# Front of image 0 on eight cores: score slots respread, values of the second image behind the last unit, softplus read from PSUM

## The edit

The plan of image 0's front: rough scores start at slot 12 (14 before), three in a slot (four where a projection of the second image stands in slots from 28 on), spread between the slot's matmuls, up to slot 73. Four of the second image's twelve Q/K projections stand ahead of the units, the other eight from slot 30 on; its four value groups stand in slots 80 to 83, behind the last unit (75). The clock keepers in the wait for the last denominators go from 38 to 6. The transposed copy of the source goes from ScalarE to VectorE. In softplus, ScalarE no longer copies the linear part out of PSUM: VectorE's clamp follows the matmul, ScalarE takes Exp and Ln tile by tile, and VectorE's last maximum reads the linear part from PSUM, which has three buffers instead of two; the products by VectorE follow tile by tile. SyncE's waits on events far behind are dropped.

```diff
-                p.norm = {0: 0, 12: 1}
-                p.project = {8 + n: n for n in range(12)} | {31 + n + n // 10: 12 + n for n in range(12)}
-                p.values = {20 + v: v for v in range(4)} | {44 + v: 4 + v for v in range(4)}
-                p.rough = {hs: [] for hs in range(14, 68)}
-                for i in range(2 * PAIRS * 32):
-                    hs = 14 + i // 2 if i < 20 else 24 + (i - 20) // 3 if i < 32 else 28 + (i - 32) // 4
-                    p.rough[hs].append((i // 32, i % 32))
-                p.max_rows = {29: 0, 41: 1, 48: 2, 54: 3, 62: 4, 70: 5}
-                p.unit = [30 + u for u in range(16 * PAIRS)]
+                p.norm = {0: 0, 9: 1}
+                p.project = {8 + n: n for n in range(12)} | {24 + n: 12 + n for n in range(4)}
+                p.project |= {30 + 2 * n: 16 + n for n in range(4)} | {51 + 2 * n: 20 + n for n in range(4)}
+                p.values = {20 + v: v for v in range(4)} | {80 + v: 4 + v for v in range(4)}
+                p.rough = {hs: [] for hs in range(120)}
+                i = 0
+                for hs in range(12, 76):
+                    for _ in range(min(4 if hs >= 28 and hs in p.project else 3, 2 * PAIRS * 32 - i)):
+                        p.rough[hs].append((i // 32, i % 32))
+                        i += 1
+                p.max_rows = {24: 0, 38: 1, 48: 2, 60: 3, 66: 4, 81: 5}
+                p.unit = [28 + u for u in range(16 * PAIRS)]
-                p.dt_apart, p.dt_clamp, p.dt_exp, p.dt_banks = 2, 3, 5, (0, 1)
+                p.dt_apart, p.dt_clamp, p.dt_exp, p.dt_banks = 2, 1, 2, (0, 2, 1)
+                p.dt_max = 4
-                p.turned_at, p.lowered_at, p.stores_at = (11, 12), (11, 12, 14, 15), (5, 11, 15, 18)
-                p.first_dt = 16
-                p.out_banks, p.low_banks = (3, 3, 0, 1), (0, 1, 2, 3)
-                p.first_half = [77, 81]
-                p.out = 86
+                p.turned_at, p.lowered_at, p.stores_at = (11, 12), (11, 12, 13, 15), (5, 11, 14, 18)
+                p.copied = 1
+                p.first_dt = 14
+                p.out_banks, p.low_banks = (6, 6, 0, 1), (0, 1, 2, 4)
+                p.first_half = [75, 79]
+                p.out = 84
...
+        def project_bank(n):
+            return bank(n % 3 if n < 12 else (4, 5, 4, 5)[n - 12] if n < 16 else 6)
+
+        def values_bank(v):
+            return bank(v % 3 if v < 4 else 4 + v % 2)
...
# TensorE, each slot
+                to_come = list(p.rough.get(hs, ()))
+                roughs(to_come[:1])
+                del to_come[:1]
                 if hs in p.project:
-                    project(p.project[hs])
+                    project(p.project[hs], to_come[:1])
+                    del to_come[:1]
                 if hs in p.values:
                     values(p.values[hs])
-                for pair, r in p.rough.get(hs, ())[:2]:
-                    rough(pair, r)
                 if hs in p.max_rows:
                     max_rows(p.max_rows[hs])
                 if hs in p.units:
                     scores(*p.units[hs])
-                for pair, r in p.rough.get(hs, ())[2:]:
-                    rough(pair, r)
+                roughs(to_come[:1])
                 if hs in p.summed:
                     head_sums(*p.summed[hs])
+                roughs(to_come[1:])
                 if p.whole and hs == p.out:
-                    pe.wait_ge(a_e, 96)
-                    keep_clock(38, bank(4))
+                    keep_clock(6, bank(7))
...
# steps_of(u): when a PSUM buffer of dt is free
-                    pe.wait_ge(m_cl, u + 1 - len(p.dt_banks))
+                    pe.wait_ge(m_dt if p.whole else m_cl, u + 1 - len(p.dt_banks))
...
# ScalarE: copies of max_rows two a slot, behind the exponentials; softplus
-                    if hs == p.dt_at[u] + 2:
+                    if not p.whole and hs == p.dt_at[u] + 2:
                         act.wait_ge(m_dtp, u + 1)
                         nc.scalar.activation(TT[:, u, :], dt_bank(p, u), ACT.Identity,
                                              bias=v_dtb[:, u:u + 1]).then_inc(m_lin, 1)
                         nc.scalar.activation(DT[:, u, :], DT[:, u, :], ACT.Exp).then_inc(m_e, 1)
-                        if p.whole and u == 2:
-                            setup_act(act, 0, range(3))
+                        if p.whole:
+                            setup_act(act, 0, (u,))
...
# VectorE
+                if p.whole and hs - p.out in p.turned_at:
+                    c = p.turned_at.index(hs - p.out)
+                    dve.wait_ge(g_xn, p.sourced)
+                    dve.wait_ge(f_x, 32)
+                    nc.vector.tensor_copy(XT[:, c, :].rearrange("p (w h) -> p w h", h=H),
+                                          XN[:, c, :].rearrange("p (h w) -> p w h", w=W)).then_inc(m_t, 1)
                 for u in range(6):
                     if hs == p.dt_at[u] + p.dt_clamp:
-                        dve.wait_ge(m_lin, u + 1)
+                        if p.whole:
+                            dve.wait_ge(m_dtp, u + 1)
+                        else:
+                            dve.wait_ge(m_lin, u + 1)
                         nc.vector.tensor_scalar(DT[:, u, :], dt_bank(p, u), v_dtb[:, u:u + 1], SOFTPLUS_LINEAR,
                                                 ALU.add, ALU.min).then_inc(m_cl, 1)
-                if p.whole and hs == p.dt_at[2] + 8:
-                    setup_dve(dve, 0, range(3))
+                    if p.whole and hs == p.dt_at[u] + p.dt_max:
+                        dve.wait_ge(m_ln, u + 1)
+                        nc.vector.scalar_tensor_tensor(DT[:, u, :], dt_bank(p, u), v_dtb[:, u:u + 1], DT[:, u, :],
+                                                       ALU.add, ALU.max).then_inc(m_dt, 1)
+                        if by_vector(0, u):
+                            scaled(nc.vector, 0, u)
...
# SyncE, ahead of the first loads of the scan of image 0
-                sp.wait_ge(a_rc, 8 * PAIRS)
-                sp.wait_ge(a_vc, 8)
-                sp.wait_ge(t_done, 16)
```

More of the change, by code:

```diff
@@ L349, in build @@
         assert used[0] <= at_front
+        XI1 = area([2, L])
+        staged = area([sum(words_of(shape) for _, shape in STAGED_PARTS)])
+        assert used[0] <= at_front
         used[0] = front_end
         WORK[0] = working()
+        used[0] = at_front + 9 * L
+        XN1 = area([2, L])
         MXH = area([2 * HEADS * NCH, 2], BF16)
         MX = area([2 * HEADS * NCH], BF16)
-        XI1 = area([2, L])
-        XN1 = area([2, L])
-        staged = area([sum(words_of(shape) for _, shape in STAGED_PARTS)])
+        assert used[0] <= at_front + 12 * L
         mask_f, selhead_f = parts("staged_pack", staged)
@@ L464, in plan @@
                 p.first_dt = 24
+                p.copied = 2
                 p.out_banks, p.low_banks = (0, 1, 2, 0), (0, 1, 2, 0)
@@ L482, in build @@
         PLANS = [plan(0), plan(1)]
-        TABLES = 79
+        TABLES = 77
         def copies_of(n):
@@ L681, in front_pe, with project @@
             PT = WORK[p.image][0]
-            def project(n):
+            def project(n, between=()):
                 image, t, k, h = n // 12, n // 4 % 3, n // 2 % 2, n % 2
                 pe.wait_ge(g_xn, 2 * (image + 1))
-                if n >= 13:
+                if n >= 16:
                     pe.wait_ge(a_qkc, copies_of(n - 1))
+                    pe.wait_ge(a_rc, 4 * begun(p.max_rows, hs))
+                elif n >= 14:
+                    pe.wait_ge(a_qkc, copies_of(n - 2))
                 elif 3 <= n < 12:
                     pe.wait_ge(a_qkc, copies_of(n - 3))
-                if image:
-                    pe.wait_ge(a_rc, 4 * begun(p.max_rows, hs))
                 for c, m in enumerate(CT):
-                    mm = nc.tensor.matmul(bank(6 if image else n % 3), (w_q, w_k)[k][0:m, c, t, :],
+                    if c == 1:
+                        roughs(between)
+                    mm = nc.tensor.matmul(project_bank(n), (w_q, w_k)[k][0:m, c, t, :],
                                           IMAGE_NORMED[image][0:m, c, HALF * h:HALF * h + HALF],
@@ L702, in values @@
                     pe.wait_ge(a_qkc, copies_of(9 + v))
-                elif v == 4:
-                    pe.wait_ge(a_qkc, copies_of(23))
-                else:
-                    pe.wait_ge(a_vc, 1 if v == 3 else v)
-                if v >= 4:
-                    pe.wait_ge(a_rc, 4 * begun(p.max_rows, hs))
+                elif v == 3:
+                    pe.wait_ge(a_vc, 1)
+                elif v < 6:
+                    pe.wait_ge(a_e, 96)
+                else:
+                    pe.wait_ge(a_vc, v - 1)
                 for j in (2 * v, 2 * v + 1):
                     for c, m in enumerate(CT):
-                        mm = nc.tensor.matmul(bank(6 if v >= 4 else v % 3)[:, 256 * (j % 2):256 * (j % 2) + C],
+                        mm = nc.tensor.matmul(values_bank(v)[:, 256 * (j % 2):256 * (j % 2) + C],
```

(59 more changed lines are left out.)

5 lines of the change are left out of this document (3 added, 2 removed).

## The program it belongs to

```python
x = x + attention(_gn(x), ...)     # 6 heads of 32, softmax over 1024 positions, projection
x = x + selective_scan(_gn(x), ...)
x = x + topk_conv(_gn(x), ...)
x = x + chunk_scan(_gn(x), ...)

# attention
attn = softmax(einsum('bhnd,bhmd->bhnm', q, k) * DIM_HEAD ** -0.5)
out = einsum('bhnm,bhmd->bhnd', attn, v);  out = out @ proj_w.T + proj_b
# head of the selective scan
x_dbl = einsum('bkdl,kcd->bkcl', xs, x_proj_weight)      # xs: 4 orders of the positions
dts, Bs, Cs = x_dbl[:, :, :R], x_dbl[:, :, R:R + N], x_dbl[:, :, R + N:]
dts = einsum('bkrl,kdr->bkdl', dts, dt_projs_weight)
dt = softplus(dts + dt_projs_bias)
```

## Baseline

| | before |
|---|---|
| median of 3 runs (lowest to highest) | 1485.82 us (1480.08 to 1488.08) |
| the profiled execution: time, span | 1477.34 us, 1475.5 us |
| spans of the eight cores | 1465.3 to 1475.5 us |
| busy, share of span: PE / DVE / ACT / POOL | 74% / 76% / 36% / 48% |
| mean granted TensorE clock, slowest core | 0.880 |

### One profiled run, no edit

One profiled execution on the slowest core, in us unless ns is written; L12 is line 12 of the kernel. 1 busy time (PEld: TensorE's weight loads), 2 busy tenths in 40 slices (PEclk: granted clock), 3 DMA queues, 4 the chain that ended last, 5 costly groups with the idle time before them and its releaser, 6 DMA issues. The chain is left out here.

```text
span 1475.5 us, 11649 instructions; the slowest of 8 cores (1465.3 to 1475.5 us)
## 1 busy us (share of the span) xinstructions
PE 1089.5 (74%) x3635; PEld 349.7 (24%) x3635; DVE 1117.1 (76%) x1224; ACT 535.7 (36%) x754; POOL 707.3 (48%) x364
## 2 busy tenths in 40 slices
PE   5998999937899899598548597565546656657696
PEld 2333322301122122122223353111111111223352
DVE  1744673168799889999886755799999997868654
ACT  2233444254566454556202332233333332202330
POOL 1000000038788688874602640688879884006430
PEclk9899999967999999798679599799889989768698
DMA  5000000289866886663800000798698650000000
GB/s 155 1 1 8 8 10 14 61 229 235 210 157 146 205 205 152 155 168 85 283 0 0 1 1 1 172 246 207 171 233 202 166 147 1 0 0 1 0 1 22
DMA packets 45965, 149.72 MB, mean 101 GB/s; under 512 B 9104, under 2 KB 9104, under 8 KB 45776
## 3 DMA queue, kind: packets, MB, share of 16 engines
q1 hardware_dynamic: 40816, 145.96, 39.3%
q10 hardware_dynamic: 5088, 3.02, 0.9%
HBM read 128.93 MB, written 18.40 MB: 100 GB/s over the span
## 5 line engine op out<-in xcount | busy, mean ns | idle before, releaser
L1485 POOL TENSOR_TENSOR arena<-arena 128x1024 f32<-128x1024 f32 x192 | 446.2, 2355 | 89.6 <-POOLq L2167 41.7
L1184 PE MATMUL ps<-arena,later_pack 128*32 128x512 f32 x768 | 352.0, 643 | 151.5 <-DVE arena L1415 97.6
L1401 DVE TENSOR_TENSOR_SCAN ps<-ps,arena 128x512 f32<-128x512 f32 (+1 forms) x224 | 361.8, 1621 | 24.0 <-ACT ps L1331 16.3
L1331 ACT ACTIVATE ps<-arena,later_pack 128x512 f32<-128x512 f32 (+1 forms) x288 | 234.6, 831 | 350.6 <-DVE arena L1415 285.9
L1415 DVE TENSOR_TENSOR arena<-ps,arena 128x512 f32<-128x512 f32 (+1 forms) x224 | 187.1, 862 | 0.0
L1044 DVE TENSOR_REDUCE arena<-ps 128x1 bf16<-128x512 f32 x192 | 120.9, 686 | 85.9 <-PE ps L727 85.0
L1184 PEld LDWEIGHTS ps<-arena,later_pack 128*32 128x32 f32 x768 | 70.4, 115 | 425.9 <-issue 387.8
L760 PE MATMUL ps<-arena 64*128 64x512 f32 x384 | 122.6, 666 | 44.2 <-ACT arena L952 22.3
L952 ACT ACTIVATE arena<-ps 128x512 f32<-128x512 f32 x192 | 103.8, 592 | 131.1 <-PE ps L760 128.5
L1501 POOL TENSOR_TENSOR arena<-arena 128x1024 f32<-128x1024 f32 x40 | 94.1, 2353 | 65.2 <-DVE arena L1401 63.1
L672 POOL TENSOR_TENSOR XN<-XN,X 128x512 f32<-128x512 f32 (+1 forms) x8 | 10.1, 1267 | 225.3 <-DMA X<-softmax_denominators 225.3
(11 more groups left out here) (190 smaller groups left out, 1287.2 us busy)
## 6 DMA issues: line engine op xcount, KB each, us to landing
arena<-scan_dt SPq DMA_DIRECT2D x96, 512.0 KB, 5.1
arena<-scan_dtu SPq DMA_DIRECT2D x96, 512.0 KB, 6.9
arena<-scan_bc SPq DMA_DIRECT2D x32, 512.0 KB, 10.5
scan_dt<-arena SPq DMA_DIRECT2D x8, 512.0 KB, 11.7
scan_dtu<-arena SPq DMA_DIRECT2D x8, 512.0 KB, 10.6
scan_dt<-arena SPq DMA_DIRECT2D x8, 256.0 KB, 9.9
scan_dtu<-arena SPq DMA_DIRECT2D x8, 256.0 KB, 11.1
XN<-arena SPq DMA_DIRECT2D x24, 64.0 KB, 2.5
```

The costliest lines, as they stand in the source:

```text
L1184: mm = nc.tensor.matmul(ps[3][32 * q:32 * q + 32, HALF * h:HALF * h + HALF], sel_y[:, r, :], step[:, i % NBUF, HALF * h:HALF * h + HALF], ...
L1331: nc.scalar.activation(decay_place(i, p, last), dt_slots[i // 2 % dt_ring][:, cols], ACT.Exp, scale=v_na[:, at:at + 1]).then_inc(m_da, 1)
L1401: nc.vector.tensor_tensor_scan(h, rate[:, way], h_in[:, o], first if p else 0.0, ALU.mult, ALU.add).then_inc(m_h, 1)
L1485: pool.tensor_tensor(step[:, i % NBUF, :], du_slots[i // 2 % du_ring], Bb[2 * (k // 2) + f], ALU.mult).then_inc(m_bu, 1)
```

## On the chip

New time over old: 0.9676, so faster.

| | before | after |
|---|---|---|
| median of 4 runs (lowest to highest) | 1484.55 us (1480.08 to 1488.08) | 1437.5 us (1430.49 to 1439.64) |
| ratio, 95% interval | | 0.9676, 0.9631 to 0.9721 |
| profiled execution: time, span | 1477.34, 1475.5 us | 1439.51, 1437.7 us |
| first unit, mean of the cores | 74.3 us | 80.3 us |
| last head sums, mean of the cores | 257.7 us | 220.5 us |

A forecast was written before the change was run, and what follows sets the result against it. The prediction took TensorE to bound the front up to the last unit, except for a stretch of rough scores ahead of the units; gains of 11 + 6 + 7 = 24 us gave 1462 us, range 1449 to 1475 us.

The forecast's parts named there:

- Up to the last unit TensorE bounds the front: Image 0's front: TensorE busy about 95% of most stretches; three maxima a slot press VectorE less, worth some microseconds.
- the term of 11 us: Stretch up to the last unit: clock staying up, up to 10 us, plus some microseconds from less pressure on VectorE.
- The clock would stay up ahead of the units: Ahead of the units: projections or value groups in every slot keep TensorE's granted clock up, worth up to 10 us.
- The values' move is worth 6 us net: Second image's values, 8.5 us, leave the TensorE-bound loop for the denominators' wait, whose filler grows about 2.5 us.
- Softplus gives 8 us, of which DMA leaves 7: First clamp to scan: earlier first clamp and a shorter VectorE list give about 8 us; full DMA engines may keep some.
- Everything behind the front is unchanged: From the scan of image 0 on: work stays the same and starts when the front ends, so the gains add up.
- The strongest way to the other side: Clock falls in two other 20 us stretches, 20 us lost, and full DMA queues keep the softplus gain: about 1489 us.

## Afterwards

### Why the prediction was wrong

The forecast was 1462 us (1449 to 1475), the sum of three gains: 11 us up to the last unit, 6 us by the second image's values, 7 us in softplus. Measured were 1437.5 us against 1484.55 us. In the mean of the cores the scan of image 0 starts 41.0 us earlier: 37.2 us up to the last head sums of the attention, 1.8 us lost in the wait behind them, 5.6 us in norm and softplus.

**The main cause is the respreading of the rough scores: three a slot instead of four, and laid one by one between the slot's matmuls.** With both undone and the values, softplus and banks of the change kept, the kernel took 1479.1 us where the kernel before took 1479.4 us. In the changed plan:

| rough scores | last head sums, mean of the cores | time |
|---|---|---|
| four a slot, old order | 255.2 us | 1479.1 us |
| three a slot, old order | 247.6 us | 1469.4 us |
| four a slot, new order | 246.0 us | 1467.9 us |
| three a slot, new order | 222.4 us | 1443.8 us |

The first two rows were timed on one chip and the last two on another; the kernel before took 1479.4 and 1479.3 us on them. In the second row four projections stand in later slots (51 to 57, as in the change) than in the others (41 to 47), which moved the last head sums by 1.9 us with three in the new order (220.5 against 222.4 us).

Alone, three instead of four is worth 7.6 us up to the last head sums and the new order 9.2 us, both together 32.8; and the new order alone in the kernel of before made it 0.7% slower. The 32.8 us are what the respreading is worth in the changed plan; against the kernel before, which had two scores a slot beside the early projections and 20 with nothing beside them, this stretch gained 27.8 us (below).

The mechanism is waiting. The scores have two PSUM banks, so TensorE can be two scores ahead of VectorE's maxima (about 0.62 us each in a row) and no more. With four in a slot TensorE waits for a maximum in every slot: 0.20 us in the old order, where a slot with nothing but a unit and its scores (a plain slot) takes 3.12 us, and 0.79 us in the new order, where three scores come in a row and it takes 3.48 us. With three it waits for nobody there and the plain slot takes 2.53 us in either order; 2.07 is the slot without any. The order decides what a slot with a projection costs: 3.33 to 3.52 us ahead of the units in the old order, with a wait of 0.6 to 0.8 us in each, 2.57 us in the new one, with none (slots with a value group ahead of the units wait in both orders). An estimate from these rows: 38 slots of the units held a fourth score before, at 0.6 us where the first three cost 0.15 us each, which makes 17 us.

A part of it came through the clock. In the run with both halves undone six of the eight cores fell to half the clock ahead of the units, in the changed kernel four. On the cores that kept a clock of 1.00 there (two and four) the last head sums started at 242.9 and 216.4 us: 26.5 us of the 34.6 us between these two kernels in the mean of all cores are there without the clock.

*Up to the last unit TensorE bounds the front, since it is busy for 95% of it; fewer maxima a slot are worth some microseconds.* This is the step that failed. In the kernel before, TensorE and VectorE held each other up in every slot, and the term of 11 us priced that as a small rest. Taking out the 9.4 us that the values' move is worth in the same stretch (149.6 us of units with them, 140.2 without), the term measured 27.8 us (37.2 - 9.4). Only in the changed kernel does TensorE alone set the plain slot. The busy shares did not say so: a rough score is recorded with 0.4 us in both kernels, waiting or not, and what it cost the slot, 0.15 or 0.6 us, could be read only from the distance from one slot to the next. And the 95% were those of slots with projections (19.2 of 20 us from 80 to 120 us); where plain slots prevailed, from 180 to 220 us, TensorE was busy for 18.0 and 18.2 of 20 us. The Trainium skill, "Perfetto Trace Analysis", section "Identifying the Most-Contended Engine", says that matmul busy share is no good measure of how near TensorE is to its limit, because the instructions are pipelined. These traces agree: from 180 to 220 us it was 18.0 and 18.2 of 20 us before and 20.0 and 19.7 after, 10% more, where a plain slot took 19% less.

*The clock would stay up ahead of the units, worth up to 10 us.* Half right, and not what the time rests on. Four cores kept the full clock from 60 to 80 us and came to their first unit 5 to 11 us earlier than the other four, but the metric is the slowest core, and that one fell to half the clock as before (0.65 and 0.50 from 60 to 80 us). Projections in every slot did not keep the clock up: with three scores in the old order and the same projections, it was 0.61 and then 0.50 for 40 us on one core, and the first unit came at 99.9 us in the mean. TensorE had waited 0.6 to 0.8 us in every slot before it fell. Such waits don't decide it alone, since with four scores from the first unit on and the same slots and waits ahead of it two of the eight cores stayed at 1.00. The Trainium skill, "TensorE: Matmul & The Clock Gate", section "A second HAM failure mode: psum-queue depth-cycling", describes a kernel whose short idles between matmul groups, from cycling through PSUM banks, make the clock go up and down between the two levels. These traces agree in part: behind short waits in every slot the clock fell once, stayed down for 20 to 40 us and came back, and on some cores it did not fall.

*The values' move is worth 6 us net.* Right in kind, small in size: with the values put back among the units and 38 keepers, the units took 9.4 us more (8.5 forecast), and the wait behind them took 14.2 us. Against the kernel before, where the wait was 11.4 us and is 13.2 now, the move is worth 7.6 us (9.4 - 1.8). What stands in that wait is what makes its length: GpSimd had finished the operand of the output projection's second half 1.7 us before TensorE came to it in the kernel before, 2.7 us in the changed kernel and 4.1 us with the values put back, in the mean of the cores. So TensorE was still busy with keepers, maxima's rows and, in the changed kernel, the last values when it could have gone on; less of it in the wait might give back up to 2.7 us, and that was not tried.

*Softplus gives 8 us, of which DMA leaves 7.* The stage itself was forecast well: 24 us from the first clamp to the last product, 23.9 measured, and the first clamp came 3.1 us sooner after the output projection (20.8 against 23.9 us, slowest cores). Of that, 5.6 us reached the scan's start in the mean of the cores and 1.8 us on the slowest (54.0 against 55.8 us), because SyncE's first load of dt waited 7.7 us for the first store of dt to land, with 2 MB of B and C blocks issued just ahead of it. With the old softplus alone put back, it took 4.3 us longer from the output projection's second half to the scan (56.3 against 52.0 us), and the whole time did not differ beyond the intervals. That the B and C blocks are what held the store was not tried; the loads were not moved.

*Everything behind the front is unchanged.* That held: 1141 to 1148 us from the scan's start to the end before, 1137 to 1147 us after.

*The strongest way to the other side, about 1489 us by two more falls of the clock,* did not come in the changed kernel, though a fall of twice the length came with three scores in the old order, and still left that one 0.7% faster than before.

What stays open: the 47 us of the medians and the 41 us of the profiled front lie 6 us apart, and the two profiled executions themselves differ by 37.8 us (1477.34 and 1439.51 us). The interval of the ratio runs from 41 to 55 us, so they don't contradict each other, but the control with only four projections moved gave 35 us on another chip with the same length of units (140.9 us), and no trace says where that difference lies. Three scores a slot in the plan of the kernel before was not run, so how the gain splits between number, order and the places of the other work is known for the changed plan only.

### What to carry to other kernels

Where two engines hand tiles to each other through two buffers, price an added tile by the distance from one slot to the next in the timeline, not by the busy time of either engine, and look which of the two waits: as long as the first engine waits for nobody, a tile is nearly free (0.15 us here), and the next one, which waits for a buffer, costs a whole turn (0.6 us). The sum of an engine's busy time and its wait is the slot in any case, and says nothing of who sets it. How many tiles stand in a slot and where they stand in it are one decision: the halves alone were worth 7.6 and 9.2 us here, both 32.8, and the order without the number made the kernel slower. Look at the same pattern wherever it occurs, also ahead of the loop that seems to matter: with three scores in the old order, 19.5 of the 27.1 us up to the last head sums were lost there, to waits and to the clock that fell.

### What the runs showed of the hardware

The granted clock is not a property of the program alone. In one execution of the changed kernel four cores ran at 1.00 from 60 to 80 us and four at 0.51 to 0.66, with the same instructions, and the difference at the first unit was up to 11 us (74.9 against 85.9 us). Before, where TensorE had 20 rough scores to do alone, each behind a maximum, all eight fell (0.51 to 0.57).

A maximum of 128x1024 that reads PSUM directly costs hardly more: 1.28 us, the same as the clamp, where the maximum from SBUF took 1.21 us before. The strided transposed copy of 128x1024 took 1.0 us on VectorE (2.01 us for two) and 1.93 us on ScalarE (3.86 us for two).
